# Pass two of a fused graph layer: a dense tile's two halves over two edge steps instead of one

## The chip, the cores and the metric

One core of a Trainium2 chip runs the whole kernel. The metric is the device time of one execution in microseconds (us); three runs of the kernel before gave 1950.98, 1952.22 and 1953.8, median 1952.22.

## The reference

x has 100000 rows (nodes) of 256 float32. There are 25000 edges, sorted by destination, each with a weight.

```python
h = relu(layernorm(x))
for W, b in ((W1, b1), (W2, b2), (W3, b3)):   # self loops added; norm = 1/sqrt(deg src * deg dst)
    h = segment_sum((h @ W)[src] * norm, dst) + b
x = x + h
h = relu(layernorm(x))
x = x + h @ W_edge        # 256 x 256, zero but at [src, dst] of the edges
```

The three layers are linear, so they are one product with W1 W2 W3 after three rounds of aggregation. A node without edges other than its self loop needs only the product of its normalised row. W_edge is zero unless an edge has both ends under 256; the kernel counts those on the chip and skips the last product where there is none.

## The kernel before, in words

**Dense work.** The rows are cut into 196 tiles of 512 (four blocks of 128). For each tile, SP loads it (`load`, L373); VectorE takes its statistics (`bn_stats`, L627, four a tile) and, in small operations from L637 to L707, scale and shift (`rs`, `nb`), with a square root by ScalarE between (L1003); ScalarE normalises four blocks into `xn` (`normalise`, L983); TensorE transposes them into PSUM (`transposes`, L1126), ScalarE copies them out as `hT` (`evac`, L992), TensorE multiplies with W123 (`dense`: a bias matmul at L1133, eight matmuls at L1137), VectorE adds x (`add`, L615), SP stores (L379). From the transposes on, a tile is worked in two halves of two blocks (the argument k of `transposes`, `evac`, `dense` and `add`); each half has its own PSUM bank. `xin` and `osb` have four slots: `load(d)` waits until both halves of tile d - 4 are added (`mm_used` at 2d + 2), `store(d)` until its own are.

**Edge work.** 100 edge steps of 2 x 128 edge rows each are gone through three times (passes one, two, three). In a step of pass two POOL gathers the rows of the edges (`msg`, L512), VectorE builds a selection matrix S (L682), TensorE sums with it (`sums`, L1153, once for each of the two tiles), ScalarE copies one row of each sum into row 0 of the next tile's `msg` (`copy_row`, L967), so that a run of edges that crosses tiles is carried on, and VectorE updates the state (`update`, L783, twice) that SP stores (L417) for the next pass and loads as `own` rows (L402). In a step with edge index e, the gather and S belong to e, the sums to e - 1, the updates to e - 2, the store to e - 4.

**Order.** Each engine runs one `step` function, called by `run_steps` in the order of the list that `plan` writes: pairs (edge index or None, tile or None); -1 is a step without edges that does not move the edge index on. In the step of tile d, TensorE transposes both halves of tile d - 1, multiplies half 1 of tile d - 2, then stands the first sum, then multiplies half 0 of tile d - 1, then the second sum; ScalarE evacuates both halves of tile d - 1 and normalises tile d; VectorE takes statistics of d and adds both halves of tile d - 2. ScalarE's order in a step of pass two is: square root, carry copy for the first sum, evacuations, four normalises, carry copy for the second sum. VectorE's: statistics, small operations, an add, S, small operations, the two updates, an add. Eleven tiles go ahead of pass one; pass one has a tile in each of its 100 steps and one alone after every fifth; four tiles stand between passes one and two, 57 are spread over the 100 steps of pass two, and four stand between pass two and pass three, which has none.

Every step is synchronised by semaphores: `wait_ge` ahead of an instruction holds the engine's whole queue behind it.

Of the kernel before, what the change touches and what calls it, by code (L numbers as in the profile page):

```python
# [34 lines left out]
DENSE = (N + ROWS - 1) // ROWS  # L35
# [5 lines left out]
STEPS = TILES // 2  # L41
# [3 lines left out]
SLOTS = 4  # L45
# [4 lines left out]
GAP = 4  # L50
# [5 lines left out]
def gnn(nc, x, idx_ends, prev_ends, col_ends, row_ends, dst_nat, src_nat, weight_nat, W1, b1, W2, b2, W3, b3, out):  # L56
    ctx = ExitStack()
    with ctx:
# [230 lines left out]
        def plan():  # L289

            dense, steps = iter(range(LEAD, DENSE + 4)), []

            def both(e):
                steps.append((e, next(dense)))

            def alone(n):
                for _ in range(n):
                    steps.append((-1, next(dense)))
            for e in range(STEPS):
                both(e)  # L300
                if e % EVERY == EVERY - 1:
                    alone(1)
            for _ in range(GAP):
                both(None)
            left = DENSE - LEAD - len(steps) - GAP
            for j in range(STEPS):
                more = (j + 1) * left // STEPS > j * left // STEPS
                steps.append((STEPS + j, next(dense) if more else None))
            for _ in range(GAP):
                both(None)  # L310
            alone(4)
            steps.extend((e, None) for e in range(2 * STEPS, EDGES))
            steps.extend((None, None) for _ in range(GAP))
# [13 lines left out]

        NO_EDGES = (None,) * 5

        def run_steps(step):  # L330

            chain, es = LEAD, NO_EDGES
            for e, d in plan():
                if e != -1:
                    es = (e, *es[:4])
                now = NO_EDGES if e == -1 else es
                step(now, d, chain)
                chain += width(now, d) > 0

        def wait_past(eng, semaphore, value):  # L340

            if value > 0:
                eng.wait_ge(semaphore, value)
# [12 lines left out]
        def _(sp):  # L356
# [67 lines left out]

            def step(es, d, c):
# [49 lines left out]
        def _(pool):  # L475
# [43 lines left out]

            def step(es, d, c):  # L520

# [70 lines left out]
        def _(dve):  # L592
# [25 lines left out]
            def step(es, d, c):  # L618
# [3 lines left out]
                dense, added = is_dense(d), is_dense(back(d, 2))  # L622
                n = 8 if k == 1 else 4 if dense else 0
# [69 lines left out]
                if added and k == 1:  # L693
                    add(d - 2, 1)
                if hi:
# [13 lines left out]
                if k2:  # L709
                    update(e2, k2, q)  # L710
                if added and k != 1:
                    add(d - 2, 1)
                if k2 == 3:
# [136 lines left out]
            for g in range(GROUPS):  # L850
                for c in range(RING * g, RING * (g + 1)):
                    onehots(c)
                if g == 1:
                    flags()
                if g == 3:
                    biases()
                if g == 4:
                    ranks()
                if g == 5:
                    inner_keys()  # L860
                if g in LEAD_GROUPS:
                    step(NO_EDGES, LEAD_GROUPS.index(g), LEAD_GROUPS.index(g))

# [31 lines left out]
            for d in range(len(LEAD_GROUPS), LEAD):  # L895
                step(NO_EDGES, d, d)
            run_steps(step)


# [44 lines left out]
        def _(act):  # L944
# [50 lines left out]

            def step(es, d, c):
                e, e1, e2 = es[0:3]
# [12 lines left out]
                elif k1:  # L1010
# [32 lines left out]
            for d in range(LEAD):  # L1043
                step(NO_EDGES, d, d)
            run_steps(step)


# [17 lines left out]
        def _(pe):  # L1065
# [118 lines left out]

            def step(es, d, c):
# [24 lines left out]
                if k2 == 3:  # L1210
                    results(e2, 1).then_inc(fin_mm, 1)

            for g in range(GROUPS):
# [10 lines left out]
                if g in LEAD_GROUPS:  # L1224
                    if LEAD_GROUPS.index(g) == 0:

                        pe.wait_ge(s_rows, 9 * 16)
                    step(NO_EDGES, LEAD_GROUPS.index(g), LEAD_GROUPS.index(g))
            pe.wait_ge(s_hist, 1)
# [4 lines left out]
            for d in range(len(LEAD_GROUPS), LEAD):  # L1234
                step(NO_EDGES, d, d)
            run_steps(step)


# [75 lines left out]
```

## Time and profile before

| | us |
|---|---|
| median of three runs | 1952.22 |
| lowest, highest | 1950.98, 1953.8 |
| the profiled execution | 1950.87 |
| its span, first to last instruction | 1949.2 |
| TensorE matmul busy (share of the span) | 1696.4 (87%) |
| TensorE weight loads | 1332.0 (68%) |
| VectorE | 1597.0 (82%) |
| ScalarE | 1083.4 (56%) |
| GpSimd (POOL) | 1165.4 (60%) |
| mean granted TensorE clock | 0.986 |

The shares are averages over stages that have different limits: pass one runs to about 950 us, pass two from there to about 1400, pass three to the end. Instructions that only wait, branch or issue DMAs are not counted as busy. A timeline row gives the start, the duration, the engine, the line, the operation with its operands, the count of instructions merged in it, and in brackets the idle time ahead of it with what ended it.

### The profile page before, as it was taken

How to read it: one execution, taken by the hardware profiler on the slowest of the kernel's cores; microseconds unless marked ns; L12 is line 12 of the kernel's file. 1: busy time of each engine (PE TensorE's matmuls, PEld its weight loads, DVE VectorE, ACT ScalarE, POOL GpSimd, SP SyncE). 2: the span in 40 equal slices, each digit the busy share in tenths (PEclk: the TensorE clock that was granted, in tenths of full speed). 3: DMA queues.
4: the chain of work that ended last, by engine and by line, in shares of the span. 5: the costliest groups of instructions: out<-in, count | busy, mean ns of one | idle time of the engine just before them, and what ended most of it. 6: DMA issues, size and time to landing. Idle time of an engine off the chain costs nothing. (4 is left out here: it accounts for less than half of the span.)

```text
span 1949.2 us, 32315 instructions
## 1 busy us (share of the span) xinstructions
PE 1696.4 (87%) x8432; PEld 1332.0 (68%) x8534; DVE 1597.0 (82%) x6301; ACT 1083.4 (56%) x2576; POOL 1165.4 (60%) x1224
## 2 busy tenths in 40 slices
PE   8887889898988989899888888988988888888886
PEld 3556777777777777777666666767766667676764
DVE  9999999999999999999888888888756556565564
ACT  1326888888888888888655555555622222222221
POOL 5005777777777777775244444444257777777775
PEclk9998999999999999999999999999999999999998
DMA  5236999999999999999799999999866666666663
GB/s 150 90 96 214 330 335 347 320 333 344 336 328 336 343 331 329 330 342 333 251 332 315 327 323 329 327 324 320 273 201 201 197 192 203 195 199 200 192 205 116
DMA packets 214443, 525.82 MB, mean 270 GB/s; under 512 B 40920, under 2 KB 42353, under 8 KB 214134
## 3 DMA queue, kind: packets, MB, share of 16 engines
q1 hardware_dynamic: 145174, 369.40, 54.0%
q0 software_dynamic: 54400, 128.11, 23.3%
q10 hardware_dynamic: 14688, 26.23, 3.8%
q8 instruction: 73, 1.20, 0.2%
q14 instruction: 108, 0.88, 0.1%
HBM read 291.96 MB, written 235.28 MB: 270 GB/s over the span
## 5 line engine op out<-in xcount | busy, mean ns | idle before, releaser
L1137 PE MATMUL bank<-W,hT 128*128 128x256 f32 x3136 | 743.4, 380 | 6.5 <-ACT hT L992 1.1
L1137 PEld LDWEIGHTS bank<-W,hT 128*128 128x128 f32 x3136 | 598.0, 191 | 85.6 <-issue 0.3
L512 POOL DMA_INDIRECT msg<-states,idx_slots x400 | 384.9, 962 | 366.7 <-PE bank L1153 204.3
L512 POOL DMA_INDIRECT xe<-in_x,idx_ends_sb x400 | 384.3, 961 | 124.7 <-issue 117.3
L983 ACT ACTIVATE xn<-xin,nb,rs 128x256 f32<-128x256 f32 x784 | 406.5, 589 | 85.3 <-DVE nb L707 82.7
L967 ACT ACTIVATE msg<-bank 1x258 f32<-1x258 f32 x597 | 220.7, 370 | 396.4 <-DMA msg<-states,idx_slots 210.0
L1153 PE MATMUL bank<-msg,S 128*128 128x258 f32 x1200 | 378.9, 398 | 52.7 <-issue 46.2
L512 POOL DMA_INDIRECT tgs<-node_table,idx_tab x200 | 189.8, 949 | 208.6 <-DMA node_table<-tab 120.0
L1153 PEld LDWEIGHTS bank<-msg,S 128*128 128x128 f32 x1200 | 203.1, 191 | 137.4 <-issue 118.3
L615 DVE TENSOR_TENSOR osb<-bank,xin 128x512 f32<-128x512 f32 x392 | 269.8, 688 | 11.6 <-PE bank L1137 9.3
L627 DVE BATCH_NORM_STATS2 st<-xin 128x6 f32<-128x256 f32 x784 | 274.1, 412 | 3.2 <-DMA xin<-in_x 2.9
L1126 PE MATMUL bank<-ident,xn 128*128 128x128 f32 x1568 | 210.1, 277 | 73.2 <-ACT xn L983 73.2
L1126 PEld LDWEIGHTS bank<-ident,xn 128*128 128x128 f32 x1568 | 173.9, 141 | 130.1 <-ACT xn L983 122.8
L559 POOL DMA_INDIRECT out<-osb,idx_out x200 | 200.6, 1003 | 72.4 <-issue 60.0
L1179 PE MATMUL bank<-W,tT 128*128 128x256 f32 x800 | 209.6, 385 | 0.1
L992 ACT ACTIVATE hT<-bank 128x512 f32<-128x512 f32 x392 | 206.0, 573 | 1.7 <-PE bank L1126 1.3
L783 DVE SCALAR_TENSOR_TENSOR rows<-rows,inv_all,bank 128x257 f32<-128x257 f32 x200 | 94.6, 474 | 109.7 <-ACT msg L967 108.9
L1179 PEld LDWEIGHTS bank<-W,tT 128*128 128x128 f32 x800 | 154.0, 194 | 24.1 <-issue 0.3
L1003 ACT ACTIVATE sq<-vv 128x4 f32<-128x4 f32 (+2 forms) x196 | 40.6, 207 | 219.3 <-DVE vv L658 215.9
L631 DVE BATCH_NORM_STATS2 st<-xe 128x6 f32<-128x256 f32 x400 | 138.8, 409 | 0.0
L783 DVE SCALAR_TENSOR_TENSOR vout<-rows,inv_all,bank 128x257 f32<-128x257 f32 x200 | 90.9, 479 | 51.3 <-ACT msg L967 51.2
L1133 PE MATMUL bank<-bias_rhs,ones_b 128*128 128x512 bf16 x290 | 110.4, 381 | 14.2 <-ACT hT L992 14.2
(154 smaller groups left out, 1920.6 us busy)
## 6 DMA issues: line engine op xcount, KB each, us to landing
xin<-in_x SPq DMA_DIRECT2D x196, 512.0 KB, 6.0
out<-osb SPq DMA_DIRECT2D x196, 512.0 KB
states<-vout SPq DMA_DIRECT2D x200, 258.0 KB, 5.0
rows<-states SPq DMA_DIRECT2D x200, 258.0 KB
states<-msg SPq DMA_DIRECT2D x100, 258.0 KB, 7.3
own_x<-xe ACTq DMA_DIRECT2D x100, 256.0 KB
xe<-own_x SPq DMA_DIRECT2D x100, 256.0 KB, 3.5
xe<-in_x,idx_ends_sb POOLq DMA_INDIRECT x400
```

The source lines that it names most:

```text
L512: pool.indirect_dma_start(out=to, out_offset=None, in_=table, in_offset=bass.IndirectOffsetOnAxis(ap=index, axis=0), bounds_check=bound, o ...
L559: pool.indirect_dma_start(out=out, out_offset=bass.IndirectOffsetOnAxis(ap=idx_out[:, t, u:u + 1], axis=0), in_=osb[:, p, u, :], in_offset ...
L615: v.tensor_tensor(osb[:, d % SLOTS, 2 * k:2 * k + 2, :], mm[k][:, :].rearrange("p (j d) -> p j d", j=2), xin[:, d % SLOTS, 2 * k:2 * k + 2 ...
L627: last = v.bn_stats(st[:, j, :], xin[:, d % SLOTS, j, :])
L783: last = v.scalar_tensor_tensor(to, mine[:, p, u, 0:D + 1], scale, b[u][:, 0:D + 1], ALU.mult, ALU.add)
L967: a.activation(msg[0:1, e % SLOTS, u, 0:R], frm[0:1, 0:R], ACT.Copy).then_inc(carry_ready, 1)
L983: last = a.activation(xn[:, d % 2, j, :], xin[:, d % SLOTS, j, :], ACT.Relu, scale=rs[:, q, j:j + 1], bias=nb[:, q, j:j + 1])
L992: a.activation(hT[:, d % 2, k, :], tp[k][:, :], ACT.Relu).then_inc(hT_ready, 1)
L1126: last = t.transpose(tp[k][:, o:o + P], xn[:, d % 2, 2 * k + j, c * P:(c + 1) * P], ident[:, :])
L1137: last = t.matmul(mm[k][:, j * D:(j + 1) * D], hT[:, d % 2, k, o:o + P], W123[:, c, :], start=False, stop=j == 1 and c == DC - 1)
L1153: t.matmul(pse[2 * (e % 2) + u][:, 0:R], S[:, e % SLOTS, u, :], msg[:, e % SLOTS, u, :], start=True, stop=True)\
L1179: t.matmul(mm[q][:, u * D:(u + 1) * D], tT[:, o:o + P], W123[:, c, :], start=c == 0, stop=False)
```

## The change

Only `plan`, and what each engine's step takes from it, changes. An entry of the plan now says, beside edge index and tile, which halves are worked in the step: those transposed and evacuated, those multiplied ahead of the first sum, those multiplied between the sums. `whole` gives the order of before. `split` writes two entries: the first loads tile d, takes its statistics and normalises it whole, transposes half 0 of tile d - 1 and multiplies half 0 of tile d - 2; the second has no tile, transposes half 1 of tile d - 1 and multiplies half 1 of tile d - 2. Pass two becomes 50 splits (100 edge steps, 50 tiles), with 7 whole tiles alone behind the 8th, 15th, 22nd, 29th, 36th, 43rd and 50th. VectorE adds what the step before multiplied between the sums at its first add, and what the step itself multiplied ahead of the first sum at its second. The wait for the slot of `osb` moves into `add`. Passes one and three and the steps between are as before.

```diff
+            def upto(which, half):
+                todo = list(range(max(done[which], 0), min(half, 2 * DENSE)))
+                done[which] = max(done[which], half)
+                return todo
+
+            def whole(e):
+                d = next(dense)
+                steps.append((e, d, upto(0, 2 * d), upto(1, 2 * d - 2), upto(1, 2 * d - 1)))
+
+            def split(e):
+                d = next(dense)
+                steps.append((e, d, upto(0, 2 * d - 1), [], upto(1, 2 * d - 3)))
+                steps.append((e + 1, None, upto(0, 2 * d), [], upto(1, 2 * d - 2)))
...
-            left = DENSE - LEAD - len(steps) - GAP
-            for j in range(STEPS):
-                more = (j + 1) * left // STEPS > j * left // STEPS
-                steps.append((STEPS + j, next(dense) if more else None))
+            pairs = STEPS // 2
+            left = DENSE - LEAD - len(steps) - GAP - pairs
+            for j in range(pairs):
+                split(STEPS + 2 * j)
+                if (j + 1) * left // pairs > j * left // pairs:
+                    whole(ALONE)
...
-            for e, d in plan():
-                if e != -1:
+            chain, es, before = LEAD, NO_EDGES, lead(LEAD - 1)[3]
+            for e, d, *halves in plan():
+                if e != ALONE:
                     es = (e, *es[:4])
-                now = NO_EDGES if e == -1 else es
-                step(now, d, chain)
+                now = NO_EDGES if e == ALONE else es
+                step(now, (d, *halves, before), chain)
+                before = halves[2]
...
             def add(d, k):
 
+                if k == 0:
+                    wait_past(dve, o_st[d % SLOTS], 16 * (d // SLOTS))
                 dve.wait_ge(mm_ready, 2 * d + k + 1)
...
-                if added:
-
-                    wait_past(dve, o_st[(d - 2) % SLOTS], 16 * ((d - 2) // SLOTS))
-                    add(d - 2, 0)
+                for h in halves_before:
+                    add(h // 2, h % 2)
...
-                if added and k != 1:
-                    add(d - 2, 1)
+                for h in first_halves if k != 1 else []:
+                    add(h // 2, h % 2)
...
-                if is_dense(back(d, 1)):
-                    evac(d - 1, 0)
-                    evac(d - 1, 1)
+                for h in halves[1]:
+                    evac(h // 2, h % 2)
...
-                if is_dense(back(d, 1)):
-                    transposes(d - 1, 0)
-                    transposes(d - 1, 1)
-                if is_dense(back(d, 2)):
-                    dense(d - 2, 1)
+                for h in turned:
+                    transposes(h // 2, h % 2)
+                for h in first_halves:
+                    dense(h // 2, h % 2)
                 if k2 == 3:
                     edge_transposes(e2)
                 if k1:
                     sums(e1, 0)
-                if is_dense(back(d, 1)):
-                    dense(d - 1, 0)
+                for h in last_halves:
+                    dense(h // 2, h % 2)
```

## Rows read from the trace of the kernel before

**Rows 1.** Windows: us; PE, PEld, DVE, ACT, POOL busy us; clock; DMA share; GB/s.

```profile
980.00:1380.00 400.00, 355.28 (x1727) 280.24 (x1753) 338.12 (x1315) 229.73 (x558) 174.60 (x185) 1.00 0.96 325
```

**Rows 2.** Waits of TensorE, VectorE and GpSimd, 980 to 1380 us: total us, times, longest.

```profile
PE bank L1153 <- issue: 43.3, 80, 0.6
...
DVE vout L783 <- ACT msg L967: 47.3, 79, 1.0
...
POOL msg L512 <- PE bank L1153: 194.9, 92, 3.6
```

**Rows 3.** Line view of L627 in pass two: ns min/median/max, first and last start.

```profile
L627 DVE BATCH_NORM_STATS2 st<-xin x228: 406/410/429, 957.8 to 1382.6; 128x6 f32<-128x256 f32 x114
```

**Rows 4.** Timeline at the end of pass two: start us, us, engine, line.

```profile
1387.04 1.40 DVE L627 BATCH_NORM_STATS2 st<-xin 128x6 f32<-128x256 f32 x4
```

**Rows 5.** Timeline of one D step and the N step behind it.

```profile
1209.26 1.40 DVE L627 BATCH_NORM_STATS2 st<-xin 128x6 f32<-128x256 f32 x4
...
1211.36 0.69 DVE L615 TENSOR_TENSOR osb<-bank,xin 128x512 f32<-128x512 f32 x1
...
1213.39 2.08 ACT L983 ACTIVATE xn<-xin,nb,rs 128x256 f32<-128x256 f32 x4 [0.52 <-DVE nb L707]
1213.44 0.60 PE L1153 MATMUL bank<-msg,S 128*128 128x258 f32 x2
...
1213.87 0.38 PE L1133 MATMUL bank<-bias_rhs,ones_b 128*128 128x512 bf16 x1
...
1214.10 0.69 DVE L615 TENSOR_TENSOR osb<-bank,xin 128x512 f32<-128x512 f32 x1
...
1215.37 0.36 ACT L967 ACTIVATE msg<-bank 1x258 f32<-1x258 f32 x1
1215.77 0.48 DVE L783 SCALAR_TENSOR_TENSOR vout<-rows,inv_all,bank 128x257 f32<-128x257 f32 x1 [0.39 <-ACT msg L967]
...
1215.83 0.67 PE L1153 MATMUL bank<-msg,S 128*128 128x258 f32 x2
1216.60 0.38 ACT L967 ACTIVATE msg<-bank 1x258 f32<-1x258 f32 x1 [0.87 <-PE bank L1153]
...
1217.01 0.48 DVE L783 SCALAR_TENSOR_TENSOR vout<-rows,inv_all,bank 128x257 f32<-128x257 f32 x1 [0.76 <-ACT msg L967]
...
1217.08 0.67 PE L1153 MATMUL bank<-msg,S 128*128 128x258 f32 x2 [0.57 <-issue]
1217.41 0.74 DVE L627 BATCH_NORM_STATS2 st<-xin 128x6 f32<-128x256 f32 x2
```

**Rows 6.** Timeline behind pass two: an add of VectorE that waits for TensorE.

```profile
1395.35 0.38 PE L1133 MATMUL bank<-bias_rhs,ones_b 128*128 128x512 bf16 x1
...
1397.49 0.69 DVE L615 TENSOR_TENSOR osb<-bank,xin 128x512 f32<-128x512 f32 x1 [0.37 <-PE bank L1137]
```

**Rows 7.** Timeline, TensorE: end of an N step, eight transposes, next bias matmul.

```profile
1202.05 0.67 PE L1153 MATMUL bank<-msg,S 128*128 128x258 f32 x2
...
1202.56 1.04 PE L1126 MATMUL bank<-ident,xn 128*128 128x128 f32 x8
...
1203.44 0.38 PE L1133 MATMUL bank<-bias_rhs,ones_b 128*128 128x512 bf16 x1
```

**Rows 8.** Line view of L373: landing of loads, 980 to 1380, then 930 to 980 us.

```profile
DMA to landing us min/median/max: 5.4/5.8/6.5
...
DMA to landing us min/median/max: 4.3/4.8/5.3
```

**Rows 9.** Windows view: end of pass one, then a busier stretch of DMA.

```profile
930.00:980.00 50.00, 42.58 (x208) 34.32 (x211) 40.82 (x154) 28.09 (x66) 14.55 (x16) 0.97 0.82 264
...
400.00:450.00 50.00, 44.66 (x224) 35.38 (x227) 47.76 (x205) 43.02 (x102) 35.75 (x38) 1.00 1.00 343
```

**Rows 10.** Timeline, TensorE, at the start of pass two.

```profile
962.67 1.06 PE L1153 MATMUL bank<-msg,S 128*128 128x258 f32 x2 [3.56 <-DMA msg<-states,idx_slots]
...
963.95 3.02 PE L1137 MATMUL bank<-W,hT 128*128 128x256 f32 x8
```

More of the change, by code:

```diff
@@ L289, in plan @@
         def plan():
[L291 to L298, printed above, removed]
+            dense, steps, done = iter(range(LEAD, DENSE + 4)), [], [2 * LEAD - 2, 2 * LEAD - 3]
+            def upto(which, half):
+                todo = list(range(max(done[which], 0), min(half, 2 * DENSE)))
+                done[which] = max(done[which], half)
+                return todo
@@ L299, in plan @@
+            def whole(e):
[5 more added lines that the diff above has]
+                steps.append((e + 1, None, upto(0, 2 * d), [], upto(1, 2 * d - 2)))
             for e in range(STEPS):
-                both(e)
+                whole(e)
                 if e % EVERY == EVERY - 1:
-                    alone(1)
+                    whole(ALONE)
@@ L303, in plan @@
             for _ in range(GAP):
-                both(None)
-            left = DENSE - LEAD - len(steps) - GAP
-            for j in range(STEPS):
-                more = (j + 1) * left // STEPS > j * left // STEPS
-                steps.append((STEPS + j, next(dense) if more else None))
-            for _ in range(GAP):
[L310 to L313, printed above, removed]
@@ L314, in plan @@
-            return steps
+                whole(None)
+            pairs = STEPS // 2
[3 more added lines that the diff above has]
+                if (j + 1) * left // pairs > j * left // pairs:
+                    whole(ALONE)
+            for e in range(STEPS + 2 * pairs, 2 * STEPS):
+                steps.append((e, None, [], [], []))
+            for _ in range(GAP):
+                whole(None)
+            for _ in range(4):
+                whole(ALONE)
@@ L316, in edge_pass, with lead @@
+            steps.extend((e, None, [], [], []) for e in range(2 * STEPS, EDGES))
+            steps.extend((None, None, [], [], []) for _ in range(GAP))
+            return steps
+        def lead(d):
+            return (d, [h for h in (2 * d - 2, 2 * d - 1) if h >= 0], [2 * d - 3] if d > 1 else [], [2 * d - 2] if d else [],
+                    [2 * d - 4] if d > 1 else [])
         def edge_pass(e):
@@ L423, in store_edges, with step @@
                         .then_inc(plain_st[p], 16)
-            def step(es, d, c):
+            def step(es, halves, c):
+                d = halves[0]
                 if is_dense(d):
@@ L518, in gather_x, with step @@
                     gather(xe[:, e % SLOTS, j, :], x, idx_ends_sb[:, e, j:j + 1], xe_ld[e % SLOTS])
-            def step(es, d, c):
+            def step(es, halves, c):
                 e, k = es[0], edge_pass(es[0])
@@ L616, in add, with step @@
                                 xin[:, d % SLOTS, 2 * k:2 * k + 2, :], ALU.add).then_inc(mm_used, 1)
-            def step(es, d, c):
+            def step(es, halves, c):
+                d, _, first_halves, _, halves_before = halves
                 e, e2, e3 = es[0], es[2], es[3]
@@ L621, in step @@
                 q, hi = c % 2, width(es, d)
-                dense, added = is_dense(d), is_dense(back(d, 2))
+                dense = is_dense(d)
                 n = 8 if k == 1 else 4 if dense else 0
@@ L692, in step @@
                     v.tensor_tensor(yyv[:, 0:hi], yy[:, 0:hi], vv[:, 0:hi], ALU.mult).then_inc(recip3_done, 1)
-                if added and k == 1:
-                    add(d - 2, 1)
+                for h in first_halves if k == 1 else []:
+                    add(h // 2, h % 2)
                 if hi:
@@ L710, in step @@
                     update(e2, k2, q)
-                if added and k != 1:
-                    add(d - 2, 1)
+                for h in first_halves if k != 1 else []:
+                    add(h // 2, h % 2)
                 if k2 == 3:
@@ L861, in _ @@
                 if g in LEAD_GROUPS:
-                    step(NO_EDGES, LEAD_GROUPS.index(g), LEAD_GROUPS.index(g))
+                    step(NO_EDGES, lead(LEAD_GROUPS.index(g)), LEAD_GROUPS.index(g))
             dve.wait_ge(oh_used, RING + HT)
@@ L895, in _ @@
             for d in range(len(LEAD_GROUPS), LEAD):
-                step(NO_EDGES, d, d)
+                step(NO_EDGES, lead(d), d)
             run_steps(step)
@@ L994, in _, with step @@
             chains = [0]
-            def step(es, d, c):
+            def step(es, halves, c):
+                d = halves[0]
                 e, e1, e2 = es[0:3]
@@ L1043, in _ @@
             for d in range(LEAD):
-                step(NO_EDGES, d, d)
+                step(NO_EDGES, lead(d), d)
             run_steps(step)
@@ L1183, in results, with step @@
                                 start=False, stop=True)
-            def step(es, d, c):
+            def step(es, halves, c):
+                _, turned, first_halves, last_halves, _ = halves
                 e1, e2 = es[1], es[2]
                 k1, k2 = edge_pass(e1), edge_pass(e2)
-                if is_dense(back(d, 1)):
-                    transposes(d - 1, 0)
-                    transposes(d - 1, 1)
-                if is_dense(back(d, 2)):
-                    dense(d - 2, 1)
+                for h in turned:
+                    transposes(h // 2, h % 2)
+                for h in first_halves:
+                    dense(h // 2, h % 2)
                 if k2 == 3:
@@ L1227, in _ @@
                         pe.wait_ge(s_rows, 9 * 16)
-                    step(NO_EDGES, LEAD_GROUPS.index(g), LEAD_GROUPS.index(g))
+                    step(NO_EDGES, lead(LEAD_GROUPS.index(g)), LEAD_GROUPS.index(g))
             pe.wait_ge(s_hist, 1)
@@ L1234, in _ @@
             for d in range(len(LEAD_GROUPS), LEAD):
-                step(NO_EDGES, d, d)
+                step(NO_EDGES, lead(d), d)
             run_steps(step)
```

3 lines of the change are left out of this document (1 added, 2 removed).

## The prediction

> Below, D and N are the steps of pass two before (edge step with a tile, edge step without); A and B are the two steps of a split tile after; "alone" is a step without edges. A half is two of a tile's four 128-row blocks: its transposes, its evacuation, its matmuls (M), its add.
>
> **What bounds the kernel now.** First the table of stretches. In pass two TensorE is busy 355 of 400 us, VectorE 338, the DMA engines 0.96 at 325 GB/s [rows 1]: all are nearly full, and none is. So next, the waits of that stretch: TensorE waits 43.3 us ahead of L1153, the edge sums, VectorE 47.3 us at L783 for ScalarE's copy of a row, and nobody waits for a transfer to speak of [rows 2]. That looks like a carry chain that leaves TensorE empty wherever there is no tile: 80 waits of 0.54 us, two in each of 40 N steps. The change would fill those holes. Whether that shortens a step must be read from the order of time, so third the timeline of one D and N [rows 5]. With the first statistic of the D step (1209.26) as zero: statistics 0, first add 2.10, ScalarE's normalise (L983) 4.13, its copy of the carry row for tile 1 (L967) 6.11, the second sum of D (L1153) 6.57, the next carry copy 7.34, VectorE's second update of N (L783) 7.75, and the next D's statistics 8.15. **Each item releases the next; it is a closed loop of 8.15 us.** The copy at 6.11 stands behind the four normalises in ScalarE's queue (2.08 us), these wait for VectorE's nb, and that is behind the statistics. N's second update needs the carry after D's second sum, and the next statistics stand behind that update. TensorE's matmuls for the tile lie beside the loop: the empty 0.57 us ahead of N's sum is a wait within it, not its cause.
>
> How much is pass two? From the first statistic of its first tile, 957.8 [rows 3], to that of the first tile behind it, 1387.04 [rows 4], are 429.3 us with 57 tiles (228 statistics, four a tile). Counted from the plan, 57 of 100 steps are D and 43 N, and 14 D are followed directly by a D or by the end. So 429.3 = 43 x 8.15 + 14 x y, y = 5.63 us for a D step on its own.
>
> **The change, part by part.** The plan makes 50 pairs A, B (50 tiles, all 100 edge steps) and 7 alone steps (the other 7 tiles). Nothing is removed or added in work; what moves is halves. Forecast: 50 pairs of length P and 7 alone steps of length X.
>
> *The loop in a pair.* A keeps the statistics, the small operations and all four normalises; copy, sum, carry copy and update stand in the same order. So P is 8.15 us at least, and taking one transpose and one M out of A shortens nothing in it. Cost 0, hidden by nothing: it was never on the loop.
>
> *The add at 2.10.* Before, this add reads a half multiplied a whole step earlier. Now it reads the half that TensorE multiplied in the B just before. From rows: the carry copy is 0.81 ahead of the next statistics (1216.60 to 1217.41), the sum follows that copy by 0.48 (1217.08), the half's bias matmul follows the sum by 0.43 (1213.44 to 1213.87) [rows 5], so it starts 0.10 into the next A. An add starts 2.14 after its bias matmul (1395.35 to 1397.49) [rows 6]: at 2.24, not 2.10. Behind it on VectorE are y, S and nb, for which normalise waits. So P = 8.15 + 0.14, I take 8.30. Bounds: 0 (if the half is early) to 0.5.
>
> *The add in B.* A's half starts at 3.7 (its sum at 3.3, + 0.43) and is ready at 5.9, where D's second add started at 4.84 (1214.10). The next two waits of VectorE, 0.39 and 0.76 ahead of the updates [rows 5], cover that 1.06: cost 0. Without them it would be up to 1.
>
> *Transposes.* The half in B stands between two sums; four take half of 0.88 (1202.56 to 1203.44) [rows 7], and the carry copy takes longer: cost 0.
>
> *The alone steps.* Here TensorE first does M for the two halves of the tile before last and then one of the next, and VectorE adds the first two at the end of the same step. B's second sum is at 0.10 + 1.96 = 2.06 (an M takes 1213.87 to 1215.83) [rows 5]; eight transposes start 0.51 later (1202.05 to 1202.56) and the first bias 0.88 after them [rows 7], at 3.45. Its add starts at 5.6; the second bias is at 5.4, its add at 7.55, and ends 0.69 later [rows 6]: X = 8.2 us. Bounds: 5.5 (a D's 5.63 without edges) to 9.
>
> *Loads.* SP's load of tile d waits for the second half of tile d - 4. Before, both its adds were done two tile steps earlier, and the order of SP's queue was the limit. Now that add is the one at 2.24 in the A just before; so SP issues at 2.97 what the next A needs at 8.30, with 5.3 us to land. Behind the load on SP are the store of vout, the store of the tile and the load of rows; their own conditions (updates at the end of A) come later, so they lose nothing, except behind an alone step, where vout's store waits some 5 us; vout has four slots. The landing takes 5.4 to 6.5, median 5.8 in pass two, and 4.3 to 5.3, median 4.8, at the end of pass one [rows 8], where the DMA share is 0.82 [rows 9]. After the change the same bytes go through in a tenth more time, 0.96 falls to about 0.87, and the load no longer stands directly behind two others; I take 4.8: hidden, with 0.5 us to spare. At 5.8 it would not be (rival 2). The Trainium skill (DMA: Bandwidth & Descriptors, "Anatomy of one DMA — SWDGE (gpsimd) path") fits a DMA issued by GpSimd as 2.0 us plus its bytes at 436 GB/s, by which a 512 KB load would take an estimated 3.2 us and rival 2 could not happen; SP's loads here show 4.3 at least, so the measurement decides.
>
> *POOL.* A gather waits for a sum three steps before its use; that of B's second sum goes out some 1.2 us later. POOL spends 194.9 us of this stretch in that wait [rows 2], and the waits view lists no engine that waits for its landing there: cost 0; if it were late, ScalarE's copy would be.
>
> *Clock.* The A behind an alone step has no M, so TensorE is empty there from about 3.4 to 6.57. The one gap of this size in pass two, 3.56 us at its start, was followed by a spell at the lower clock: the sum pair took 1.06 us and eight matmuls 3.02 [rows 10], where otherwise the pair takes 0.67 and a whole M 1.96 [rows 5], and the granted clock of those 50 us is 0.97 [rows 9]. Six such pairs, each with an M late by 0 to 1.4: 0 to 8 us, I take 4.
>
> *Sum.* 43 pairs at 8.30, 7 at 8.15 (the first, and six behind an alone step, whose early half is long ready), 7 alone at 8.2: 356.9 + 57.1 + 57.4 = 471.4, less 429.3, is 42 us, with the clock 46 us. Seven more pairs cost 57, seven alone steps 57, and fourteen D gave back only 79. Against the profiled execution, 1950.87 us, that is 1996.9; the median of the runs shown stands 1.35 above it: **1998 us**, 2.4% slower.
>
> **Rivals.**
> 1. *TensorE is the bound and its holes are filled: faster.* 43 N x 1.08 us = 46 us, 1906. For it: the 43.3 us of waits [rows 2]. The Trainium skill (Perfetto Trace Analysis, "Optimization Strategy") says that where the busiest engine changes over time, interleaving these regimes may help, which is this change; by that alone the time would be 1906. Against: the loop. If it were cut, VectorE's own work (8.15 less its waits 0.39 and 0.76, some 7.0 a pair) gives 50 x 7.0 + 57.4, or 1930. It decides where a pair falls under (429.3 - 57.4) / 50 = 7.44 us. A pair moves 8.15 us x 325 GB/s, 2.65 MB [rows 1], so this needs 356 GB/s; the best stretch shown has 343 at a share of 1.00 [rows 9]. 5 in 100.
> 2. *The load binds.* At 5.8 to land, a pair and an alone step take 2.97 + 5.8 = 8.77: 57 x 8.77 = 499.9, 2023. For it: the median [rows 8]; against: it was measured at a higher share. 14 in 100.
> 3. *The alone steps are cheap and the add is not late:* X = 5.5, P = 8.15: 446 us, 1969. For it: a D step on its own takes 5.63; against: two halves multiplied and added in one step. 17 in 100.
> 4. *No effect,* a gain in pairs (to 7.4) that the alone steps eat: 1952. 4 in 100.
>
> **The numbers.** Forecast 60 in 100. Two in ten may be left out: the range, 1966 to 2018, holds the forecast with its bounds, rival 3 and the lower part of rival 2, and leaves out rival 1, rival 4 and rival 2 at full price. About 0.2%, 4 us, is what a measurement of this kernel can tell from no change: faster 0.05, same 0.04, slower 0.91.
>
> **What would show it.** Right: A statistics 8.2 to 8.4 apart, normalise still ahead of the carry copy and the second sum right behind that; the add at L615 waits about 0.14 for TensorE; alone steps near 8 with both late adds waiting for TensorE; TensorE's waits not gone but moved to A's second sum (about 1 us each); passes one and three as before. Wrong: pairs under 7.5; statistics waiting for xin (rival 2); alone steps near 5.5 (rival 3).

## The result and the profile after

| | before | after |
|---|---|---|
| median, us | 1952.7 (4 runs, 1950.98 to 1953.8) | 2010.15 (4 runs, 2007.25 to 2012.51) |
| the profiled execution; its span, us | 1950.87; 1949.2 | 2007.25; 2005.5 |
| pass two, first statistic of its first tile to that of the first tile behind it, us | 957.78 to 1387.04: 429.3 | 954.24 to 1443.27: 489.0 |

The change makes the kernel slower: ratio 1.0301, interval 1.0288 to 1.0315; forecast 1998, range 1966 to 2018. Of the 56.4 us between the two profiled executions pass two holds 59.7, while its first tile starts 3.5 us earlier.

The windows view of the kernel after; columns as in [rows 1]. The first stretch is that of [rows 1], the second the first two pairs, the third a stretch behind an alone step, the fourth two undisturbed pairs.

```profile
980.00:1380.00 400.00, 332.38 (x1529) 257.92 (x1556) 304.82 (x1170) 218.96 (x496) 155.85 (x165) 0.97 0.88 289
...
954.24:976.07 21.83, 11.87 (x48) 8.67 (x48) 15.16 (x54) 9.50 (x22) 10.44 (x11) 0.77 0.61 191
...
1040.90:1044.30 3.40, 3.18 (x10) 2.54 (x10) 2.36 (x10) 1.35 (x3) 1.89 (x2) 0.50 0.81 226
1051.89:1068.61 16.72, 14.38 (x69) 11.02 (x69) 13.56 (x53) 9.74 (x23) 7.56 (x9) 1.00 0.93 306
```

Every engine and the DMA are less busy than in [rows 1]. No resource has become the bound; the steps have become longer. Waits of the same 400 us, against [rows 2]:

```profile
DVE osb L635 <- PE bank L1156: 60.8, 82, 1.8
PE bank L1172 <- issue: 53.5, 47, 3.1
...
DVE vout L802 <- ACT msg L986: 20.6, 46, 1.3
...
DVE st L648 <- DMA xin<-in_x: 1.4, 5, 0.3
```

TensorE's 80 small waits ahead of the sums are now 47 larger ones, 53.5 us instead of 43.3: the holes moved into the A steps. VectorE now waits mostly in its adds (60.8 us) and less for the carry copy (20.6 instead of 47.3); for loads it waits 1.4 us. One pair, the timeline to set beside [rows 5] (L648 statistics, L635 add, L1002 normalise, L986 carry copy, L1172 sum, L802 update, L390 load):

```profile
1060.25 1.40 DVE L648 BATCH_NORM_STATS2 st<-xin 128x6 f32<-128x256 f32 x4
1060.43 0.38 PE L1152 MATMUL bank<-bias_rhs,ones_b 128*128 128x512 bf16 x1
...
1062.57 0.69 DVE L635 TENSOR_TENSOR osb<-bank,xin 128x512 f32<-128x512 f32 x1 [0.17 <-PE bank L1156]
...
1063.29 0.33 SPq L390 DMA_DIRECT2D xin<-in_x  x1
...
1064.59 2.08 ACT L1002 ACTIVATE xn<-xin,nb,rs 128x256 f32<-128x256 f32 x4 [0.55 <-DVE nb L726]
1066.27 0.69 DVE L635 TENSOR_TENSOR osb<-bank,xin 128x512 f32<-128x512 f32 x1 [0.88 <-PE bank L1156]
1066.57 0.36 ACT L986 ACTIVATE msg<-bank 1x258 f32<-1x258 f32 x1
1067.03 0.67 PE L1172 MATMUL bank<-msg,S 128*128 128x258 f32 x2 [0.87 <-issue]
1067.80 0.38 ACT L986 ACTIVATE msg<-bank 1x258 f32<-1x258 f32 x1 [0.87 <-PE bank L1172]
1068.21 0.48 DVE L802 SCALAR_TENSOR_TENSOR vout<-rows,inv_all,bank 128x257 f32<-128x257 f32 x1 [0.28 <-ACT msg L986]
1068.61 1.40 DVE L648 BATCH_NORM_STATS2 st<-xin 128x6 f32<-128x256 f32 x4
```

From the statistics at 1060.25: add 2.32, normalise 4.34, carry copy 6.32, second sum 6.78, next carry copy 7.55, second update 7.96, next statistics 8.36. That is the loop of 8.15 with each item from the add on 0.21 to 0.22 later. The load goes out at 3.04. The line view of L390, 980 to 1380 us, gives the landings:

```profile
DMA to landing us min/median/max: 3.4/4.2/5.3
```

The timeline of an alone step (1025.95 to 1034.07) and of the two pairs behind it:

```profile
1025.95 1.40 DVE L648 BATCH_NORM_STATS2 st<-xin 128x6 f32<-128x256 f32 x4
...
1031.59 0.69 DVE L635 TENSOR_TENSOR osb<-bank,xin 128x512 f32<-128x512 f32 x1 [1.76 <-PE bank L1156]
...
1033.46 0.69 DVE L635 TENSOR_TENSOR osb<-bank,xin 128x512 f32<-128x512 f32 x1 [1.18 <-PE bank L1156]
...
1034.07 1.40 DVE L648 BATCH_NORM_STATS2 st<-xin 128x6 f32<-128x256 f32 x4
...
1040.62 0.91 PE L1172 MATMUL bank<-msg,S 128*128 128x258 f32 x2 [2.86 <-issue]
...
1043.53 2.29 PE L1156 MATMUL bank<-W,hT 128*128 128x256 f32 x8 [0.22 <-issue]
...
1045.86 0.69 DVE L635 TENSOR_TENSOR osb<-bank,xin 128x512 f32<-128x512 f32 x1 [1.26 <-PE bank L1156]
```

Both late adds of the alone step wait for TensorE; it takes 8.12 us. In the first pair behind it TensorE is empty for 2.86 us, then gets half its clock, 1.2 of 2.4 GHz (0.50 from 1040.90 to 1044.30 in the windows above). That gap ends late in that pair, so the slow matmuls fall into the start of the second pair: its add waits 1.26 us and it takes 9.45.

With the 57 starts of the statistics of pass two, the timeline gives this sum beside the forecast's:

| part | forecast | measured | difference |
|---|---|---|---|
| first two pairs | 8.15 + 8.30 | 21.83 | +5.4 |
| 7 alone steps | 57.4 | 54.7 | -2.7 |
| 6 first pairs behind an alone step | 48.9 | 50.6 | +1.7 |
| 6 second pairs behind one | 49.8 | 58.4 | +8.6 |
| 36 other pairs | 298.8 | 303.5 | +4.7 |
| clock term | 4 | (in the rows above) | -4 |
| pass two | 475.4 | 489.0 | +13.7 |

Of the 4.7 us of the other pairs 2.2 are 8.36 for 8.30; the rest are mainly the pairs just ahead of an alone step (8.4 to 8.8), behind which VectorE waits 0.2 to 0.4 us for the alone step's load.

### The profile page after: what moved, and what is told of

Its sections match the earlier page's. It is cut to its first block, busy times and chain, and to the rows that moved or that the text cites. A ratio compares the mean times of both kernels' runs of the same rounds, so it can differ in the third digit from the quotient of the medians.

```text
span 2005.5 us, 32308 instructions
## 1 busy us (share of the span) xinstructions
PE 1717.9 (86%) x8425; PEld 1346.7 (67%) x8534; DVE 1600.0 (80%) x6301; ACT 1100.5 (55%) x2576; POOL 1165.5 (58%) x1224
## 4 chain that ended last, share of the span: by engine, by line
PE 23%; POOL 17%; issue 8%; DVE 2%; DMA 1%; ACT 0%; SPq 0%; DVEq 0%; POOLq 0%
PE bank L1156 11%; POOL out L577 8%; POOL msg L530 8%; PE bank L1172 7%; PE bank L1145 3%; DMA msg<-states,idx_slots 1%; PE bank L1198 1%; PE bank L1152 1%; DVE osb L635 1%; PE bank L1201 0%; DVE st L648 0%; DVE S L701 0%; PE bank L1186 0%; DVE vout L802 0%; DMA rows<-states 0%
## 5 line engine op out<-in xcount | busy, mean ns | idle before, releaser
L1172 PE MATMUL bank<-msg,S 128*128 128x258 f32 x1200 | 385.8, 404 | 86.3 <-issue 63.7
L1002 ACT ACTIVATE xn<-xin,nb,rs 128x256 f32<-128x256 f32 x784 | 406.5, 589 | 90.4 <-DVE nb L726 87.9
L986 ACT ACTIVATE msg<-bank 1x258 f32<-1x258 f32 x597 | 221.7, 371 | 407.9 <-PE bank L1172 195.5
L635 DVE TENSOR_TENSOR osb<-bank,xin 128x512 f32<-128x512 f32 x392 | 270.2, 689 | 87.5 <-PE bank L1156 85.4
L1172 PEld LDWEIGHTS bank<-msg,S 128*128 128x128 f32 x1200 | 204.3, 193 | 166.4 <-issue 147.6
L1145 PE MATMUL bank<-ident,xn 128*128 128x128 f32 x1568 | 220.2, 279 | 73.5 <-ACT xn L1002 73.5
L648 DVE BATCH_NORM_STATS2 st<-xin 128x6 f32<-128x256 f32 x784 | 274.1, 412 | 5.3 <-DMA xin<-in_x 4.8
L1145 PEld LDWEIGHTS bank<-ident,xn 128*128 128x128 f32 x1568 | 178.7, 142 | 136.2 <-ACT xn L1002 123.1
L1011 ACT ACTIVATE hT<-bank 128x512 f32<-128x512 f32 x392 | 213.4, 580 | 6.9 <-PE bank L1145 6.4
L802 DVE SCALAR_TENSOR_TENSOR rows<-rows,inv_all,bank 128x257 f32<-128x257 f32 x200 | 94.6, 473 | 108.5 <-ACT msg L986 107.2
L737 DVE COPY aT<-bank 3x256 f32<-3x256 f32 x100 | 41.2, 412 | 101.0 <-PE bank L1191 101.0
L1201 PE MATMUL bank<-beta,aT 128*128 128x256 f32 x400 | 120.6, 384 | 0.0
```

Of the source, the lines that this page charges most:

```text
L648: last = v.bn_stats(st[:, j, :], xin[:, d % SLOTS, j, :])
L986: a.activation(msg[0:1, e % SLOTS, u, 0:R], frm[0:1, 0:R], ACT.Copy).then_inc(carry_ready, 1)
L1002: last = a.activation(xn[:, d % 2, j, :], xin[:, d % SLOTS, j, :], ACT.Relu, scale=rs[:, q, j:j + 1], bias=nb[:, q, j:j + 1])
L1011: a.activation(hT[:, d % 2, k, :], tp[k][:, :], ACT.Relu).then_inc(hT_ready, 1)
L1145: last = t.transpose(tp[k][:, o:o + P], xn[:, d % 2, 2 * k + j, c * P:(c + 1) * P], ident[:, :])
L1172: t.matmul(pse[2 * (e % 2) + u][:, 0:R], S[:, e % SLOTS, u, :], msg[:, e % SLOTS, u, :], start=True, stop=True)\
```

## The experiments

The theory: the price has three parts, the plan (more pairs, and seven alone steps, in place of D steps on their own), the alone steps (an add of the half just multiplied), and a loop through ScalarE's queue that splitting leaves as it is. The rivals: the load (rival 2), TensorE and its clock, the split itself. Ratios are against the kernel before on the same chip.

### The plan and the alone steps

**e1_pairs_whole.** The kernel before with the new order of steps, tiles whole:

```diff
-            for j in range(STEPS):
-                more = (j + 1) * left // STEPS > j * left // STEPS
-                steps.append((STEPS + j, next(dense) if more else None))
+            pairs = STEPS // 2
+            left -= pairs
+            for j in range(pairs):
+                both(STEPS + 2 * j)
+                steps.append((STEPS + 2 * j + 1, None))
+                if (j + 1) * left // pairs > j * left // pairs:
+                    alone(1)
```

> Only the dealing of the change, without the halves: pass two of the kernel before as 50 pairs (a step with a whole tile, a step without) and 7 alone steps, as in the changed plan. Loop theory: the pairs stay at 8.15 us, since the loop through the statistics, ScalarE's normalises and the carry does not care for the matmuls; the alone steps take 5.0 to 5.6 us (one late half instead of two): 50 x 8.15 + 7 x 5.3 = 445 us against 429, so 1966 to 1972. Rival (the dealing is free, working by halves costs all): 1949 to 1957.

Measured: 1967.81 us, ratio 1.0085 [1.0069, 1.0102]. The timeline of a pair and an alone step behind it:

```profile
1017.21 1.40 DVE L631 BATCH_NORM_STATS2 st<-xin 128x6 f32<-128x256 f32 x4
...
1025.36 1.40 DVE L631 BATCH_NORM_STATS2 st<-xin 128x6 f32<-128x256 f32 x4
...
1030.34 1.40 DVE L631 BATCH_NORM_STATS2 st<-xin 128x6 f32<-128x256 f32 x4
```

The pair takes 8.15, the alone step 4.98 us, much as the theory had it: the plan alone costs about 16 of the 57 us. With whole tiles an alone step costs 5, with split ones 8.1.

**e2_alone_late.** The change, but an alone step multiplies the two halves due by the order of the pairs and not three, so that VectorE adds one half that the step itself multiplied, and not two:

```diff
+            def late(e):
+                d = next(dense)
+                steps.append((e, d, upto(0, 2 * d), upto(1, 2 * d - 3), upto(1, 2 * d - 2)))
...
-                    whole(ALONE)
+                    late(ALONE)
```

(the second edit in pass two alone)

> The changed kernel, but an alone step multiplies two halves instead of three (it keeps the lag of the pairs), so the pair behind it has its two halves. Loop theory: the alone step falls from 8.1 to about 6.2 us (13 us over seven), TensorE's empty 2.9 us behind it and the lower clock with its late add go (6 x 1.4), and the pair behind it loses 0.3: together 20 to 26 us, 1984 to 1990. If the extra 11 us over the forecast are loads that land late, and not the clock: only the 13 us, 1997.

Measured: 2004.47 us, 1.0266 [1.0249, 1.0283]: most of the saving did not come. One line of the waits, 980 to 1380 us, says where it went:

```profile
DVE st L652 <- DMA xin<-in_x: 19.2, 22, 2.6
```

The alone steps have less to do, and so the loads in and behind them, which wait for the add of the second half of tile d - 4, come late: 10.5 of the 19.2 us stand ahead of the statistics behind the six alone steps, the rest in the pairs about them. Here rival 2 is at work. To take it out:

**e5_five_slots** (the change) and **e10_alone_late_five** (with e2's edit): a fifth slot of xin, so that a load waits for tile d - 5. The room comes from a scratch row of 4 KB (`bsum`), which is laid into the memory of another buffer.

```diff
+XIN = 5
...
-                wait_past(sp, mm_used, 2 * d + 2)
+                wait_past(sp, mm_used, 2 * d + 10 - 2 * XIN)
```

> The changed kernel with a fifth slot for loaded tiles (a small scratch tensor shares another's memory to make room), so a load goes out one pair earlier. Loop theory: the load was nearly hidden in the changed kernel (2.2 us of waits in all), so 2003 to 2009, no more than 5 us better than 2010. If the load is what the pairs wait for: 20 us and more better, under 1990.

> The kernel with the alone step of two halves (2004.5 us instead of the 1984 to 1990 expected; its VectorE waited 21.6 us for loads) with the fifth slot. Theory: what the shorter alone step gave was taken back by the load behind it, which has only the length of that step to land; with the fifth slot the 20 to 26 us against the changed kernel come out: 1983 to 1990. Rival (the alone step is not the cost it was taken for): 2000 to 2005.

Measured: 2003.19, 1.0251 [1.0234, 1.0268], and 1980.88, 1.0143 [1.0126, 1.016]. In e5 VectorE waits for no load from 980 to 1380 us and the pair stays 8.36. e5 lies 7 us under the change, so of the 57 us the load can be no more than that. The timeline of e10, an alone step and the pair behind it:

```profile
1021.95 1.40 DVE L653 BATCH_NORM_STATS2 st<-xin 128x6 f32<-128x256 f32 x4
...
1028.19 1.40 DVE L653 BATCH_NORM_STATS2 st<-xin 128x6 f32<-128x256 f32 x4
...
1036.28 1.40 DVE L653 BATCH_NORM_STATS2 st<-xin 128x6 f32<-128x256 f32 x4
```

and its windows view:

```profile
980.00:1380.00 400.00, 341.60 (x1610) 265.28 (x1641) 319.66 (x1234) 229.24 (x521) 165.07 (x176) 1.00 0.90 303
```

Alone step 6.25 us, pair behind it 8.09, next pairs 8.36, clock 1.00 in these 400 us. e10 came out 2 us under the 1983 expected. The 22.3 us between e5 and e10 are the second add of a half just multiplied, 7 times some 1.9 us, and the spells at half clock behind it.

**e13_mix_five.** Five slots, 43 split tiles and 14 whole tiles, each in an edge step by e2's order, no alone step:

```diff
+            e = STEPS
+            for j in range(pairs - left):
+                split(e)
+                e += 2
+                if j % 3 == 0 and j:
+                    late(e)
+                    e += 1
```

> The changed kernel with five slots of xin and another plan: 43 split tiles and 14 whole tiles each in one edge step, spread among them, no step without edges. Theory (the fall from 1952 to 2003 is the price of 7 alone steps and 7 more pairs, not of the split itself, which costs 0.21 us a pair): 43 pairs of 8.36 and 14 edge steps with a tile of 5.6 to 6.3 us, 438 to 448 us for pass two against 429.3: 1960 to 1972 us. Rival (the split itself costs, through the lower clock or later halves): 1980 to 2000 us, with granted clock under 0.98 in pass two.

Measured: 1965.42, 1.0064 [1.0049, 1.0079]. In its timeline pairs take 8.36 (8.12 behind a whole step), whole steps 6.25. The plan undone, 2.5% (e5) has become 0.6%: some 37 us were the additional pairs and the alone steps. What is left, 12 us, is by estimate the split itself, 14 times some 0.75 for the whole steps (a D on its own takes 5.4 to 5.8 in the kernel before) and 30 times 0.21 for the pairs that take 8.36, less the 5 us that the fifth slot wins ahead of pass two (below).

### The loop

**e3_copy_first** (the change) and **e4_before_copy_first** (the kernel before): in pass two ScalarE's carry copy for the second sum stands ahead of the four normalises.

```diff
+                if k1 == 2:
+                    carry(e1, first)
                 if is_dense(d) and k != 1:
                     normalise(d, q)
...
-                if k1:
+                if k1 in (1, 3):
```

(carry is the copy at L986 with its waits)

> The changed kernel, with one change in ScalarE's order in pass two: the carry copy for the second sum goes ahead of the four normalises. Loop theory: this cuts the loop; the second sum then waits for its matmuls alone (some 1.0 us earlier) and the add is no longer late; a pair falls from 8.36 to between 7.4 (VectorE) and 7.9 (load or DMA): 20 to 41 us, 1969 to 1990. Rival (the pair is bound by TensorE, the load or the DMA engines, not by ScalarE's order): 2005 to 2015.

> The kernel before with the same change in ScalarE's order. Loop theory: in the kernel before the second sum of a step with a tile starts 6.57 us after the statistics, just when its matmuls end (4.61 + 1.96) and just when the copy behind the normalises allows it; so moving the copy gives nothing as long as the tile's matmuls stand whole in one step: 1948 to 1957. Rival (the normalises alone hold the loop, the halves matter for nothing): each of 43 pairs up to 1 us shorter, 1910 to 1935.

Measured: e3 2001.24, 1.0258 [1.024, 1.0275]; e4 1952.88, 1.0006 [0.9996, 1.0015]. e4 came as expected. A D and its N in its timeline:

```profile
1026.45 1.40 DVE L627 BATCH_NORM_STATS2 st<-xin 128x6 f32<-128x256 f32 x4
...
1034.51 1.40 DVE L627 BATCH_NORM_STATS2 st<-xin 128x6 f32<-128x256 f32 x4
```

They take 8.06 for 8.15, and those behind a D on its own 8.51 for 8.33, so that nothing is won. In this timeline TensorE is empty only for 0.57 and 0.51 us ahead of two sums, each of which follows a carry copy; from 980 to 1380 us its waits are 43.3 us in 80 times, as in [rows 2]. So a second chain, through TensorE's own queue with the whole tile in it, lies 0.09 us under the first. The split takes work out of this second chain, copy first cuts the one through ScalarE, and neither alone pays. That is read from the timeline; e6 and e11 below bear it out: with copy first and five slots a pair takes 7.46 with the split and 8.06 without.

e3 lies 11 us above what was expected. Its timeline:

```profile
985.27 1.41 DVE L648 BATCH_NORM_STATS2 st<-xin 128x6 f32<-128x256 f32 x4 [0.79 <-DMA xin<-in_x]
...
988.11 0.33 SPq L390 DMA_DIRECT2D xin<-in_x  x1
...
993.67 1.40 DVE L648 BATCH_NORM_STATS2 st<-xin 128x6 f32<-128x256 f32 x4 [0.81 <-DMA xin<-in_x]
```

and two lines of its waits, 980 to 1380 us, the second from those of SP's queue:

```profile
DVE st L648 <- DMA xin<-in_x: 37.8, 29, 2.5
```

```profile
SPq L390 <- DVE osb L635: 146.2, 43, 8.8
```

Statistics at 985.27, load at 988.11 (2.84), landed before 993.67: a second loop, statistics, add, load, statistics, of 8.40 us. The first loop was cut, and this one took over at nearly the same length. The change had made it (in the same 400 us SP's loads wait 1.9 us for adds in the kernel before, 130.0 after): the add that frees a slot now stands in the same pair as the load that waits for the slot, and the next pair needs that load.

**e6_copy_first_five.** Both edits, copy first and five slots, on the change:

> The kernel with the carry copy ahead of the normalises (2001 us instead of 1969 to 1990; 41.1 us of waits for loads) with the fifth slot. Theory: the copy did cut the loop, and the load then bound the pairs; with the fifth slot a pair takes 7.4 us (VectorE) to 7.7 (2.65 MB at 343 GB/s), and the empty 2.9 us of TensorE behind an alone step goes too: 1955 to 1975. Rival (the loop was not the bound): 1995 to 2003.

Measured: 1960.25, 1.0034 [1.0022, 1.0047], 43 us under e5. Undisturbed pairs take 7.46 to 7.65 and alone steps 6.5 to 7.5; its longest pairs, of 9.67, are second ones behind an alone step. So the loop through the carry copy behind the normalises held the pairs at 8.36. The windows view of e6:

```profile
980.00:1380.00 400.00, 350.30 (x1681) 282.36 (x1713) 330.36 (x1287) 229.23 (x545) 172.26 (x183) 0.99 0.94 318
```

**e7_add_last.** The change with five slots; in A the add of the half from the B before stands behind the two updates:

```diff
+                put_off = k == 2 and dense
-                for h in halves_before:
+                for h in [] if put_off else halves_before:
                     add(h // 2, h % 2)
...
-                for h in first_halves if k != 1 else []:
+                for h in (halves_before if put_off else []) + (first_halves if k != 1 else []):
```

> The changed kernel with five slots of xin, and in each A step the add of the half that TensorE multiplied in the B just before is moved from its place ahead of S to behind the two updates. Theory (that add, 0.17 of waiting and 0.6 of work, stands on the loop statistics, normalise, carry copy, second sum, update): the small operations start up to 0.4 us earlier, pairs of 7.9 to 8.1 instead of 8.36, 50 of them: 1983 to 1992 us against 2003.2 with five slots alone. Rival (the place of the add does not matter, because the square root of ScalarE is what the small operations wait for): pairs of 8.3 to 8.4, 2000 to 2006 us.

Measured: 1979.63, 1.0142 [1.0127, 1.0156], 24 us under e5 and somewhat below what the theory gave. The timeline of one pair, statistics, normalise and next statistics:

```profile
1009.53 1.40 DVE L649 BATCH_NORM_STATS2 st<-xin 128x6 f32<-128x256 f32 x4
...
1013.40 2.08 ACT L1004 ACTIVATE xn<-xin,nb,rs 128x256 f32<-128x256 f32 x4
...
1017.50 1.40 DVE L649 BATCH_NORM_STATS2 st<-xin 128x6 f32<-128x256 f32 x4
```

Normalise at 3.87 instead of 4.34, pair 7.97 (7.89 and 7.98 by turns). The late add was on the loop with its wait and its work: 50 pairs times 0.4 to 0.5 are 20 to 24 us.

### Is there a split that pays?

**e9_mix_copy_first_five:** e13 with the carry copy first. **e12_mix_copy_add:** e9 with e7's edit. **e11_before_copy_first_five:** the control, the kernel before with copy first and five slots, no tile split.

> The parts together, and dealt as in the kernel before: 43 split pairs and 14 edge steps with a whole tile (two halves, lag kept), no alone step; the carry copy first, the fifth slot. Theory: 43 x 7.4 to 7.7 + 14 x 6.0 to 6.3 = 402 to 419 us against 429, some 5 us for the start: 1930 to 1948, faster than both kernels. If the DMA engines bind already at 0.96: 1950 and more.

> The fastest version so far (43 split tiles, 14 edge steps with a whole tile, carry copy ahead of the normalises, five slots of xin) with the late add moved behind the updates as well. Theory (pairs of 7.5 us are set by VectorE's work and by the load, DMA share 0.96, not by the late add): no effect beyond 0.3%, 1942 to 1953 us. Rival (the late add still stands on the loop): 1925 to 1940 us.

> The kernel before with the two edits of the fastest version so far and without any split tile: the carry copy for the second sum ahead of the normalises, and a fifth slot of xin. Theory (in the kernel before no load is waited for, and the pair D, N has a second loop of 8.06 us behind the normalises, so neither edit has anything to shorten): 1950 to 1957 us, ratio 0.998 to 1.002. Rival (the gain of 1947.8 came from the two edits alone, not from split tiles): 1943 to 1949 us.

| | us | ratio |
|---|---|---|
| e9, split | 1947.82 | 0.9966 [0.9952, 0.9981] |
| e12, split | 1945.81 | 0.9957 [0.9944, 0.997] |
| e11, no split | 1945.06 | 0.9962 [0.9949, 0.9975] |

All three beat both kernels, by 0.3 to 0.4%, and they can't be told apart. The gain of e9, at the upper end of its forecast, looked like one of the split; e11, which by the theory was to win nothing, won as much: its rival was right. e12 had no effect, as expected. Where e11 and e9 won, the timelines say, from the last tile ahead of pass two to the second one behind it; first e11:

```profile
945.39 1.40 DVE L628 BATCH_NORM_STATS2 st<-xin 128x6 f32<-128x256 f32 x4
...
1387.76 1.39 DVE L628 BATCH_NORM_STATS2 st<-xin 128x6 f32<-128x256 f32 x4
```

then e9:

```profile
945.74 1.40 DVE L655 BATCH_NORM_STATS2 st<-xin 128x6 f32<-128x256 f32 x4
...
1387.83 1.39 DVE L655 BATCH_NORM_STATS2 st<-xin 128x6 f32<-128x256 f32 x4
```

442.4 and 442.1 us. In the kernel before the same two tiles stand at 950.20, behind a wait of 1.46 us for their load, and at 1392.57: 442.4. So these three go through pass two in the same time, and 4.8 of the 5.9 us by which e11's span (1943.3) is shorter were won ahead of it. Copy first alone (e4, 950.40) won nothing there, which leaves the fifth slot; e5 has that tile at 946.41, the change at 949.92.

Most pairs of e9 take 7.5 us, and yet pass two is no shorter. Three views of e9 say why, each of 980 to 1380 us: the windows, the wait for loads, and the landing of loads:

```profile
980.00:1380.00 400.00, 360.13 (x1748) 292.02 (x1779) 341.15 (x1334) 234.25 (x562) 174.82 (x185) 1.00 0.96 329
```

```profile
DVE st L655 <- DMA xin<-in_x: 19.0, 21, 2.2
```

```profile
DMA to landing us min/median/max: 5.4/6.8/9.1
```

The same three of e11:

```profile
980.00:1380.00 400.00, 356.60 (x1763) 284.21 (x1763) 335.90 (x1323) 230.32 (x560) 173.63 (x184) 1.00 0.95 326
```

```profile
DVE st L628 <- DMA xin<-in_x: 0.3, 1, 0.3
```

```profile
DMA to landing us min/median/max: 5.6/6.2/7.8
```

Without a split the DMA share is 0.95 already, and the 2.65 MB that the prediction gives a pair would be some 353 GB/s at 7.5 us, where the best stretch shown has 343 [rows 9]. The faster pairs ask for loads sooner, these land later, and VectorE waits 19.0 us for them that it did not wait before. Besides, e9's whole steps take 5.4 to 7.9 us, 6.5 in the mean, the wait for the next load included, where a D on its own takes mostly 5.4 in e11. That the DMA ends the gain is read from these lines and not shown: a kernel that moves fewer bytes was not tried. Nor was a rival: in e9 SP's loads wait for a slot once, 0.3 us, but they stand in SP's queue behind stores of vout, which wait 217.7 of these 400 us for updates; another order of that queue might send them out earlier.

## Why the prediction was right, and where not

**The loop: as forecast.** All items came in the forecast order, 8.36 for 8.30. That this order is the cause, e6 and e7 show: with the copy or the add moved out, the pair falls to 7.5 or to 8.0. That TensorE's matmuls lay beside the loop held by a narrow margin: in e4 TensorE's own chain is 0.09 us shorter, and with the copy first and five slots the pair falls to 7.46 with the split (e6) but to 8.06 without (e11).

**The late add: right place, 0.21 for 0.15.** It starts at 2.32, forecast 2.24; six hundredths in 36 pairs are some 2 us. The wait itself is 0.17, forecast 0.14; at its source the half starts 0.18 into A, not 0.10.

**The plan and the alone steps: as forecast.** 8.2 forecast, 7.6 to 8.1 measured, 2.7 us less in all. e1 measures the plan alone, with whole tiles, at +16; 50 pairs at 8.15 and seven alone steps at 4.98 less 429.3 give +13, and its start, below, the rest. The count of steps was off by one: the first N stands ahead of 957.78, so the 429.3 us hold 42 pairs and 15 D on their own (5.4 to 5.8 us each) and not 43 and 14. The plan has eight pairs more, not seven; the sum is not touched, since it goes by the 429.3.

**The load: hidden, as forecast,** with 4.2 us to land for 4.8. The text gave it 0.5 us to spare; it has 1.1 (3.04 + 4.2 for 8.36), and that is soon used up: with a shorter alone step (e2) or the first loop cut (e3) the load binds.

The Trainium skill (DMA: Bandwidth & Descriptors, "Anatomy of one DMA — SWDGE (gpsimd) path") fits a DMA issued by GpSimd as 2.0 us plus its bytes at 436 GB/s, an estimated 3.2 us for 512 KB. The fastest load after the change, issued by SP, took 3.4, near the fit; e9's took up to 9.1, and there the trace decides.

**The clock term: mis-sized.** "0 to 8 us, I take 4": the place was right, six spells, each behind an alone step. The second pairs behind took 1.43 us each more than forecast, 8.6 in all, where the text had an M late by 0 to 1.4: the upper bound was the value, and half of it was taken. The first pairs behind added 1.7: where the low clock comes early enough, their second sum takes 1.20 us for 0.67 (at 1244.45). In e10, which has no spell of low clock there, both are gone.

**The start of pass two: missed, but small.** The text priced the first pair at 8.15 and the second at 8.30; together they took 21.83, 5.4 more. The first sum, at 964.85, stands behind a gap of TensorE of 7.96 us, where [rows 10] has 3.56 (the timeline after):

```profile
964.85 1.20 PE L1172 MATMUL bank<-msg,S 128*128 128x258 f32 x2 [7.96 <-DMA msg<-states,idx_slots]
...
966.27 3.36 PE L1156 MATMUL bank<-W,hT 128*128 128x256 f32 x8
```

The granted clock is 0.77 over the two pairs. The halves are not the cause: e1, with the same plan and whole tiles, takes 22.36 us for its first two pairs (954.12 to 976.48). The plan is. VectorE works out the row numbers for the gathers (`idx_slots` and what follows it, 2.8 us) in the first edge step; first the kernel before, then the one after:

```profile
954.37 0.36 DVE L737 TENSOR_TENSOR idx_slots<-tgs,plain_rows 128x200 int32<-128x200 f32 x1
```

```profile
957.02 0.34 DVE L756 TENSOR_TENSOR idx_slots<-tgs,plain_rows 128x200 int32<-128x200 f32 x1
```

In the kernel before that step is an N, ahead of 957.78. In the new plan it has a tile, which therefore starts 3.5 us earlier, though the tile before it starts as it did (949.92 against 950.20); the tile's statistics, its first small operations and an add now stand ahead of the row numbers. So the first gather goes out at 960.69 (960.57 in e1) against 958.05, and the first sum waits for it. The net of 5.4 and 3.5 is 1.9 us.

In sum: against the 1996.9 forecast for the profiled execution, 2007.25 is 10.4 more. The clock behind the alone steps makes 8.6 + 1.7 - 4 = 6.3 of it, the other pairs 4.7, the start 1.9, the alone steps -2.7; 0.2 stay open.

**The rivals.** Rival 1 (TensorE's holes are the bound) fell: with the loop cut (e6) TensorE is no busier than in [rows 1], and undisturbed pairs stop at 7.46, over the 7.44 from which this rival would have paid. The Trainium skill's advice to interleave regimes (Perfetto Trace Analysis, "Optimization Strategy") did not help in this kernel, since the regimes mixed here share one chain; the same section's other advice, to find what blocks in the gaps and to let that start sooner, is what e6 and e7 did, and there the traces agree. Rival 2 did not decide the change, but it does decide e2 and e3. Rival 3 (alone steps of 5.5, no late add) fell: the alone steps take 7.6 to 8.1, and even e10's take 6.25. Rival 4 (shorter pairs that the alone steps eat) fell too, as the pairs take 8.36 and not 7.4.

## What to carry to other kernels

Before filling an engine's holes, follow one item around from its start to its next start: if a closed chain through another engine's in-order queue has the length of the step, filling shortens nothing, and what moves later inside that chain costs. When such a chain is cut, look at once for the next one (here add, load, statistics), and ask before whether another of nearly the same length lies beside it (here TensorE's own, in e4). Put a control beside the best version, with the same side edits and without the idea itself. Where an engine runs dry in a rearranged stage, take its lower clock at the upper bound of what the trace of before shows.

## What the hardware showed besides

- Empty TensorE was followed by half clock in this kernel at gaps of 2.86 us (the pair behind an alone step, with a gap of 1.28 and only two sums just ahead of it) as at 7.96; eight matmuls then took 2.29 to 3.36 us for 1.89. Gaps of 0.87 in each pair were not: the clock is 1.00 there.
- The same 512 KB load landed in 3.4 us at best after the change, 4.2 in the middle (DMA share 0.88), 6.2 (0.95, e11), 5.8 in the kernel before and 6.8 in e9 (both 0.96), up to 9.1: a landing time read in one version is no constant for the next.
